# Row selection for a graph layer: two of five halvings in PSUM, a copy by ACT, three halvings in SBUF

**Trace summary.** How to read it: one execution, slowest core, us unless ns; L and a number is a source line. 1 busy time by engine, 2 the same in 40 slices (tenths; PEclk the granted TensorE clock), 3 DMA queues, 4 the chain that set the end, 5 groups by cost and what they waited for, 6 DMA issues and landing times. The chain is left out here.

```text
span 3900.2 us, 45561 instructions
## 1 busy us (share of the span) xinstructions
PE 3053.0 (78%) x14002; PEld 2376.9 (61%) x14002; DVE 2801.8 (72%) x6306; ACT 1878.2 (48%) x5233; POOL 2610.5 (67%) x2312
## 2 busy tenths in 40 slices
PE   5899898989548888826889999999999999796000
PEld 4677676767437666624468777777777777575000
DVE  5798686767526565538966788888888878687267
ACT  3666766565425555506744444444544444342012
POOL 3577777777425454447767777777777777777584
PEclk9999999999768888858899999999999999898555
DMA  2000000011011111031111223333233323232632
GB/s 89 9 22 28 19 22 19 22 30 28 27 34 37 34 36 32 21 80 28 15 62 48 67 68 84 82 83 85 65 91 83 92 52 85 64 80 46 125 117 74
DMA packets 189696, 213.17 MB, mean 55 GB/s; under 512 B 127364, under 2 KB 158675, under 8 KB 181939
## 3 DMA queue, kind: packets, MB, share of 16 engines
q10 hardware_dynamic: 23328, 121.12, 8.7%
q1 hardware_dynamic: 114386, 73.40, 7.3%
q0 software_dynamic: 51776, 16.27, 5.2%
HBM read 120.45 MB, written 70.01 MB: 49 GB/s over the span
## 5 line engine op out<-in xcount | busy, mean ns | idle before, releaser
L1295 POOL DMA_INDIRECT gathered<-scratch_node_src,gather_index x1352 | 1325.8, 981 | 426.6 <-issue 411.9
L1390 PE MATMUL rows_ps<-table_plane,window_hot 128*128 128x512 f32 x5568 | 1347.7, 400 | 100.5 <-DVE picked_rows L1681 83.3
L1390 PEld LDWEIGHTS rows_ps<-table_plane,window_hot 128*128 128x128 f32 x5568 | 1051.1, 191 | 393.2 <-issue 147.5
L303 PE MATMUL conv_out<-conv_in,w_conv 128*128 128x512 f32 x3600 | 901.4, 414 | 177.8 <-DVE conv_in L174 128.2
L303 PEld LDWEIGHTS conv_out<-conv_in,w_conv 128*128 128x128 f32 x3600 | 703.7, 196 | 375.1 <-issue 151.4
L1679 DVE COPY_PREDICATED rows_ps<-window_bits,rows_ps 128x512 f32<-128x512 int32 (+4 forms) x1740 | 637.4, 366 | 49.8 <-PE rows_ps L1390 1.9
L1457 ACT ACTIVATE near_squared<-source_rows,window_rows 128x256 f32<-128x256 f32 x696 | 315.7, 502 | 632.7 <-PE rows_ps L1390 618.2
L206 DVE TENSOR_TENSOR keys<-keys 128x1024 f32<-128x1024 f32 x232 | 332.2, 1473 | 40.5 <-DMA keys<-keys 37.6
L1664 DVE TENSOR_SCALAR window_hot<-source_rows,window_rows 128x256 fp32r<-128x256 f32 x696 | 225.1, 364 | 106.6 <-PE rows_ps L1390 106.2
L1460 ACT ACTIVATE window_hot<-near_squared,one_column 128x512 fp32r<-128x512 f32 x348 | 251.7, 723 | 11.3
L375 ACT ACTIVATE relu<-relu,stat 128x128 f32<-128x128 f32 (+1 forms) x384 | 158.5, 504 | 169.7 <-POOL stat L446 169.7
(11 more groups left out here) (336 smaller groups left out, 4733.8 us busy)
## 6 DMA issues: line engine op xcount, KB each, us to landing
source_rows<-scratch_src_rows ACTq DMA_DIRECT2D x29, 1536.0 KB
scratch_edge_state<-state ACTq DMA_DIRECT2D x32, 768.0 KB
gathered<-scratch_node_src,gather_index POOLq DMA_INDIRECT x1352
scratch_expert_out<-expert_out ACTq DMA_DIRECT2D x16, 1024.0 KB, 4.0
x_raw<-in_x_dram ACTq DMA_DIRECT2D x16, 768.0 KB, 4.2
ring<-gathered SPq DMA_DIRECT2D x29, 400.0 KB, 3.1
scratch_res<-normed ACTq DMA_DIRECT2D x16, 512.0 KB, 2.6
res_group<-scratch_res SPq DMA_DIRECT2D x16, 512.0 KB
```

The source lines that it names most:

```text
L303: m = nc.tensor.matmul(out[:, bank, :].rearrange("p (b j) -> p b j", j=J), wt(a), src[par][:, b, :, dd, kh:kh + J], start=(i == 0 and q == ...
L1295: pool.indirect_dma_start(stage[par][:, f, :], None, d["node_src"], off(ap=idx[par][:, f:f + 1], axis=0))\
L1390: m = mm(gps[b % 2][:, t, :], pick_hot[b % 2][:, k, 128 * t:128 * t + 128], planes[plane][:, k, :, :].rearrange("p h c -> p (h c)"), start ...
```

**Timings so far.**

| what | value |
|---|---|
| median of 3 runs | 3906.92 us (3900.62 to 3912.79) |
| the profiled execution | 3902.04 us, span 3900.2 us |
| busy PE, DVE, ACT, POOL | 3053.0, 2801.8, 1878.2, 2610.5 us |
| matmuls of the picking, L1390 | 5568, 1347.7 us busy |
| predicated copies, L1679 | 1740, 637.4 us busy |
| fetches by POOL, L1295 | 1352, 1325.8 us busy |

**Computes.**

```python
h = (x_flat @ W_gat).reshape(M, HEADS, NUM_EXPERTS)          # M = 16384 nodes, 4 x 4 values each
src, dst = edge_index (262144 edges) and one loop per node
a_src = (h * att_src).sum(-1)
a_dst = (h * att_dst).sum(-1)
e = leaky_relu(a_src[src] + a_dst[dst], 0.2)
ee = exp(e - segment_max(e, dst)[dst])
alpha = ee / (segment_sum(ee, dst)[dst] + 1e-16)
agg = segment_sum(h[src] * alpha[:, :, None], dst) + b_gat
scores = layernorm(agg).reshape(M, HEADS, NUM_EXPERTS).mean(1)
# softmax over the two best experts, then the experts' MLPs on x, weighted
```

**Modification.** Of the five halvings DVE does two in PSUM (512 and 256 values for two edges each). ACT then copies the remaining quarter, 128 values for each edge, to a new SBUF buffer `quarter`, and that copy frees the PSUM buffer. When six batches (twelve columns) are there, DVE does the three smaller halvings in SBUF on twelve columns at once, and places those columns; so there are two placings a chunk and not one. The picking loop of DVE gets one more step at its end. To make room, the ring has seven chunks and not eight, and five small buffers of the ranking ahead of this stage are views of `quarter`.

```diff
@@ -1077,7 +1077,7 @@
 
 CW = 64
 CHUNKS = EP // CW
-RING = 8
+RING = 7
 ALL_DMA = 3
 PEC = 24
 DMAC = CW - PEC
@@ -1144,8 +1144,8 @@
         stage = [n.sb(f"gathered{i}", [128, CW, CH]) for i in range(2)]
         ring = n.sb("ring", [128, RING * CW, CH])
         bits = [n.sb(f"window_bits{i}", [128, 5, PEC], I32) for i in range(2)]
-        picked = n.sb("picked_rows", [128, PEC, 16])
-        scored = n.sb("picked_scores", [128, PEC, 16])
+        quarter = n.sb("quarter_rows", [128, PEC, 128])
+        scored = n.sb("picked_scores", [128, PEC // 2, 16])
         zg = n.sb("zT_in", [128, PC])
         w1e = n.sb("w_expert1", [128, EXPERTS, 128])
         w2e = n.sb("w_expert2", [128, EXPERTS, LAT])
@@ -1153,14 +1153,14 @@
         b2e = n.sb("b_expert2", [128, EXPERTS * LAT])
         hid = n.sb("expert_hidden", [128, 2 * EXPERTS, PC])
         ye = n.sb("expert_out", [128, GB, EXPERTS * LAT])
-        base = n.sb("rows_before", [128, 128])
-        part = n.sb("ranks_in_row", [128, 2, 128])
         last_of = n.sb("last_destination", [128, 1 + EP // 64])
         row_weight = n.sb("row_weight", [128, 1], BF16)
         rows_le = [n.sb(f"rows_not_above{i}", [128, RANKED], F32R) for i in range(2)]
-        endf = n.sb("end_float", [128, 128])
-        startf = n.sb("start_float", [128, 128])
-        none = n.sb("no_edges", [128, 128])
+        base = quarter[:, 0, :]
+        part = quarter[:, 1:3, :]
+        endf = quarter[:, 3, :]
+        startf = quarter[:, 4, :]
+        none = quarter[:, 5, :]
         near = [n.sb(f"near_squared{i}", [128, 2, 128 * BT]) for i in range(2)]
         start_i = n.sb("start_index", [128, 128], U32)
         dst_first = n.sb("first_destination", [128, 1], U32)
@@ -1383,7 +1383,7 @@
                 at = batch(c, b)
                 pe.wait_ge(S("hot_ready"), at + 1)
                 pe.wait_ge(S("hot_near"), at + 1)
-                after(pe, S("picked"), at - 1)
+                after(pe, S("quarter"), at - 1)
                 for t in range(BT):
                     for k in range(KS):
                         for plane in range(2):
@@ -1398,7 +1398,7 @@
                     if q is not None:
                         experts(q // 8, q % 8)
 
-            pe.wait_ge(S("picked"), batch(CHUNKS, 0))
+            pe.wait_ge(S("quarter"), batch(CHUNKS, 0))
             pe.wait_ge(S("join_in"), 2)
             pe.wait_ge(S("join_m"), 1)
             for k in range(2):
@@ -1502,6 +1502,13 @@
                     if SCAN_AT.get((s, 0)) == slot + 2:
                         starts(s, s % 2)
 
+            def evacuate(at):
+
+                c, b = ALL_DMA + at // NB, at % NB
+                act.wait_ge(S("halved"), 2 * at + 2)
+                after(act, S("placed"), 4 * (c - ALL_DMA - 1) + 2 * (b // (NB // 2)) + 2)
+                act.activation(quarter[:, BT * b:BT * (b + 1), :], gps[b % 2][:, :, 0:128], ACT.Copy).then_inc(S("quarter"), 1)
+
             rows_of_sources(ALL_DMA)
             rows_of_sources(ALL_DMA + 1)
             make_hot(ALL_DMA, 0)
@@ -1516,11 +1523,14 @@
                     else:
                         make_hot(c, b + 1)
                     scan_steps(at)
+                    if at:
+                        evacuate(at - 1)
                     q = expert_step(at)
                     if q is not None:
                         experts(q // 8, q % 8)
                         if q % 8 == 0 and q:
                             store_y(q // 8 - 1)
+            evacuate(SLOTS - 1)
             for s in range(CHUNKS - 2, CHUNKS):
                 starts(s, s % 2)
                 weigh(s, s % 2)
@@ -1671,23 +1681,31 @@
                 if b == 0:
                     dve.wait_ge(S("bits"), 5 * (c - ALL_DMA) + 5)
                 rows = gps[b % 2]
-                for j in range(5):
+                for j in range(2):
                     w = 16 << (4 - j)
                     if j:
-                        dve.wait_ge(S("halved"), 5 * at + j)
+                        dve.wait_ge(S("halved"), 2 * at + 1)
                     mask = bits[par][:, 4 - j, BT * b:BT * (b + 1)].unsqueeze(2).broadcast_to([128, BT, w])
                     v.copy_predicated(rows[:, :, 0:w], mask, rows[:, :, w:2 * w]).then_inc(S("halved"), 1)
-                dve.wait_ge(S("halved"), 5 * at + 5)
-                v.tensor_copy(picked[:, BT * b:BT * (b + 1), :], rows[:, :, 0:16]).then_inc(S("picked"), 1)
-
-            def place(c, par):
-
+
+            def place(c, par, half):
+
+                n_ = PEC // 2
+                done = 2 * (c - ALL_DMA) + half
                 k = c % RING
-                own = ring[:, k * CW + DMAC:(k + 1) * CW, :]
-                dve.wait_ge(S("picked"), batch(c, NB))
-                v.tensor_tensor(scored[:, :, :], picked[:, :, :], att[:, :].unsqueeze(1).broadcast_to([128, PEC, 16]), ALU.mult).then_inc(S("scored"), 1)
-                v.tensor_copy(own[:, :, HEADS:], picked[:, :, :]).then_inc(S("placed"), 1)
-                dve.wait_ge(S("scored"), c - (ALL_DMA - 1))
+                own = ring[:, k * CW + DMAC + n_ * half:k * CW + DMAC + n_ * (half + 1), :]
+                mine = quarter[:, n_ * half:n_ * (half + 1), :]
+                dve.wait_ge(S("quarter"), batch(c, (half + 1) * NB // 2))
+                for j in range(3):
+                    w = 16 << (2 - j)
+                    if j:
+                        dve.wait_ge(S("narrowed"), 3 * done + j)
+                    mask = bits[par][:, 2 - j, n_ * half:n_ * (half + 1)].unsqueeze(2).broadcast_to([128, n_, w])
+                    v.copy_predicated(mine[:, :, 0:w], mask, mine[:, :, w:2 * w]).then_inc(S("narrowed"), 1)
+                dve.wait_ge(S("narrowed"), 3 * done + 3)
+                v.tensor_tensor(scored[:, :, :], mine[:, :, 0:16], att[:, :].unsqueeze(1).broadcast_to([128, n_, 16]), ALU.mult).then_inc(S("scored"), 1)
+                v.tensor_copy(own[:, :, HEADS:], mine[:, :, 0:16]).then_inc(S("placed"), 1)
+                dve.wait_ge(S("scored"), done + 1)
                 v.tensor_reduce(own[:, :, 0:HEADS], scored[:, :, :].rearrange("p f (h e) -> p f h e", e=4), AX.X, ALU.add).then_inc(S("placed"), 1)
 
             def spread(c, par, k):
@@ -1705,7 +1723,7 @@
                 g = ring[:, k * CW:(k + 1) * CW, :]
                 dve.wait_ge(S(f"ring{par}"), 8 * (c - par) + 32)
                 if not isinstance(c, int) or c >= ALL_DMA:
-                    dve.wait_ge(S("placed"), 2 * (c - (ALL_DMA - 1)))
+                    dve.wait_ge(S("placed"), 4 * (c - (ALL_DMA - 1)))
                 dve.wait_ge(S("adb"), c + 3)
                 v.tensor_tensor(pre[:, :, :], g[:, :, 0:HEADS].rearrange("p f h -> p h f"), adb[par][:, :, :], ALU.add).then_inc(S("pre"), 1)
                 dve.wait_ge(S("pre"), c + 1)
@@ -1763,11 +1781,12 @@
 
             def picks(slot):
 
-                if slot >= 0:
+                if 0 <= slot < SLOTS:
                     c, b = ALL_DMA + slot // NB, slot % NB
                     pick(c, b, c % 2)
-                    if b == NB - 1:
-                        place(c, c % 2)
+                if slot >= 1 and slot % (NB // 2) == 0:
+                    c, b = ALL_DMA + (slot - 1) // NB, (slot - 1) % NB
+                    place(c, c % 2, 2 * b // NB)
 
             dve.wait_ge(S("starts_cleared"), 64)
             for c in range(ALL_DMA, CHUNKS):
@@ -1782,9 +1801,9 @@
                     q = expert_step(at - 2)
                     if q is not None:
                         experts(q // 8, q % 8)
-            for slot in range(SLOTS - 2, SLOTS):
+            for slot in range(SLOTS - 2, SLOTS + 1):
                 picks(slot)
-                q = expert_step(slot)
+                q = expert_step(slot) if slot < SLOTS else None
                 if q is not None:
                     experts(q // 8, q % 8)
             for s in range(CHUNKS - 2, CHUNKS):
```

**Outcome.** Run time went up by 0.52%.

The changed kernel takes 3923.67 us (median of 15 runs, 3912.06 to 3936.56), the kernel before 3906.92 us in the same comparison (15 runs, 3892.15 to 3918.50); the ratio is 1.0052, 95% interval 1.004 to 1.0064. The range named ahead, 3891 to 3917 us, does not hold it, and "within 0.3%" was the forecast. The profiled execution of after took 3930.74 us.

The account below looks back on a forecast made before the run. The prediction took POOL's unbroken fetches, not the picking, to end the edge stage. DVE's saving and ACT's copy thus summed to 0 us on the path, give or take a few: 3904 us, range 3891 to 3917.

Parts of the forecast that it names:

- within 0.3%: Whole kernel: time within 0.3% of the kernel before, chance 0.78.
- The bound: Edge stage: POOL's 1160 fetches, 1478.6 us without a wait for anybody, end the stage, not the picking.
- The sizes on DVE: DVE's picking in the edge stage: three new SBUF halvings over twelve columns at 941 + 557 + 365 ns, 310 ns a batch.
- that on ACT: ACT in the edge stage: a copy of 256 elements, about 502 ns, 175 us, on an engine half idle.
- The gain of DVE: DVE over 348 batches in the edge stage: about 560 ns gained a batch, 195 us in all.
- 0 us on the path: Edge stage: PE's batches come sooner, the last wait for POOL grows, the end stays; 0 us, give or take a few.
- the strongest way to the other side: POOL's fetches in the edge stage: SBUF halvings stretch each of 1160 by 0.02 us, giving 3927 us.
- slower by over 0.3%: Whole kernel: time over 0.3% longer than the kernel before, chance 0.11.

**Why the prediction missed: DVE's SBUF halvings hold up POOL's fetches.**

**The bound was read rightly.** The prediction said that POOL's unbroken row of fetches ends the edge stage, and not the picking by PE, DVE and ACT. It does. The change took 188 us of busy time off DVE, and the kernel got no faster; DVE's waits for POOL's columns grew from 58.4 to 105.0 us, and its last one stayed at 29.6 us (28.7 before). The larger part of the saved time went into waits of DVE for PE's picking matmuls, 124.5 us before and 312.0 after, which the prediction did not name; yet PE had done its last picking matmul 48.4 us before POOL's last fetch ended (46.5 before). And wherever the last fetch ended, the kernel ended 276.9 to 278.1 us later, in the traces of the kernel before, of the changed kernel and of four variants of them.

**The sizes on DVE were about right, that on ACT too high.** The three halvings over twelve columns were put at 941, 557 and 365 ns and took 1034, 595 and 379. The gain of DVE was put at 195 us and was 188 on the page. ACT's copy was put at 502 ns and took 381.

**The step that failed is "0 us on the path".** The prediction took POOL as an engine that waits for nobody, so that work of DVE could not touch it. It waits for no semaphore, but its instructions are not of fixed length. Moving three of the five halvings from PSUM to SBUF made the 1160 fetches 981 ns long and not 970, and the 128 scatters ahead of them 1011 and not 992. POOL's stretch from first scatter to last fetch grew from 1649.4 to 1664.0 us, 14.6 us, against 16.8 us between the medians (3906.92 and 3923.67 us; ratio 1.0052, interval 1.004 to 1.0064). The prediction did name this as the strongest way to the other side, the new SBUF halvings stretching the fetches, with 0.02 us on each of them and 3927 us, but gave slower by over 0.3% a chance of only 0.11 and put nothing for it into the sum. Measured were 0.011 us on each fetch and 0.019 on each scatter.

**That the halvings are the cause is shown by taking them away.** Without the three halvings in SBUF, and with all the rest of the change (ACT's copy, two placings a chunk, the ring of seven chunks), the fetches took 965 ns and the kernel 3902.51 us, ratio 1.0013 to the kernel before (0.999 to 1.0036). With three reductions of 92% of their length in their place, the same outputs but one SBUF input, the fetches took 966 ns and the kernel 3903.08 us, ratio 1.0008 (0.9988 to 1.0029). So it is neither DVE's time nor its writes into SBUF; what is gone in the reductions is the mask and the second reading from SBUF, and with them the predicated copy as a kind of instruction; these were not taken apart. The ring of seven chunks and the moved buffers alone, put into the kernel before, gave 967 ns and a ratio of 1.0008 (0.9983 to 1.0033).

**How one fetch is delayed can be read in the traces.** A fetch takes 0.94 to 0.95 us when left alone. Take for each fetch the DVE instruction that ran 0.16 us after it began. In the changed kernel that was an SBUF halving for 53 fetches; 42 of them took more than 0.965 us, and the 53 lost 19.0 us together against 0.945 us each. That is the whole difference to the kernel without the halvings (1119.1 us of fetches, and 1137.9 with them). Against the kernel before, the fetches' losses beside all other DVE work fell by 6.0 us, from 28.7 to 22.7, so 13.0 of the 19.0 were left. Of the scatters, 5 met an SBUF halving and were delayed, 2.7 us together. Where the loss was large, the fetch's excess was the time from its start to the end of that halving, less 0.16 us (0.158 to 0.168 in the middle eight tenths). The fetch waits for one DVE instruction to end and then goes on. The 42 had all begun 0.05 us or more after the start of the halving; the other 11 had begun 0.05 us or more ahead of it, and lost nothing. In the kernel before, 435 fetches had that point in a halving in PSUM, and 3 took more than 0.965 us; in the kernel with three reductions in the halvings' place, 89 had it in one of those, and 1 did. The Trainium skill, page SBUF — State Buffer, section "Who interferes with whom", says that a DVE instruction with two SBUF inputs contends with a GpSimd instruction that reads SBUF. This trace agrees: the halvings with mask and data both in SBUF delay the fetches, whose index column lies in SBUF, and those whose data lie in PSUM do not.

**Why so much from 116 us of DVE work** (58 sets of three SBUF halvings, 2.0 us a set): a fetch loses what is left of the one instruction that it meets. The chance to be met grows with the length, and so does the loss, so the cost should go about with the square. As an estimate from the rows, at one fetch every 1.27 us and with fetches that fall evenly, (1034² + 595² + 379²) / (2 x 1270) is about 620 ns a set, 36 us for 58 sets; 19.0 us in the fetches came. With the first 0.2 us of each halving left out, in which no fetch had its point and was delayed, the same estimate is (834² + 395² + 179²) / (2 x 1270), about 350 ns a set and 20 us. The fetches do not fall evenly, though, but at a few places that come again in set after set, so the nearness is in part luck. By this estimate batches of twelve columns save DVE its fixed costs and make the instructions that hurt POOL most. Shorter pieces in SBUF were not tried, so that is not shown.

**Why twice the halvings did not cost twice as much.** With every SBUF halving done twice in a row the fetches took 11.6 us more than in the changed kernel, and not the 25 that were expected; the ratio of 1.006 (1.0034 to 1.0087) can't be told from the changed kernel's. The trace shows why. A set is the halvings of twelve columns, here six in a row, and a fetch's point is again 0.16 us after its start. In 52 of 58 sets three fetches had their point inside the set, but 30.2 of the 30.5 us that they lost lie in the two halvings of 768 elements. A delayed fetch ends about 0.78 us after its release, and the next begins 0.30 us later; for 31 of the 48 fetches that had taken over 1.0 us that was within 0.05 us of the start of another halving, and none of them was held, and for 16 of the other 17 about 0.2 us ahead of one, with the point past the halving before or in its last 0.03 us, where little was left to lose. Of 84 fetches with their point in a halving of 384 or 192 elements, 3 took more than 0.965 us.

**What stays open.** About 1 us of the medians' difference is in no row. Why the other DVE work cost the fetches 6.0 us less than before was not tested; 3.2 us of it lie beside the building of the one-hot columns, and the two traces of the kernel before and of its variant with the ring of seven differ by 3 us. Each kernel's sums are from one trace.

**What to carry to other kernels.**

An engine without a semaphore wait is not thereby independent: where POOL's indirect DMAs end the stage, look at the spread of their durations and at which DVE instruction ran beside the long ones, before work is moved from PSUM to SBUF. Here DVE's reductions with one SBUF input and its halvings with their data in PSUM cost the fetches nothing that shows, and long instructions with two SBUF inputs were paid in POOL's time. And the 188 us saved on DVE, which waits for POOL at the end, were worth nothing, as POOL had no less to do.

**What the runs showed of the hardware that was not expected.**

- Other DVE instructions on SBUF do the same to a fetch, in the kernel before already: of the 50 fetches beside the weighting of rows (TENSOR_TENSOR, two SBUF inputs, 675 ns) 25 were longer than 0.965 us, 5.1 us together, and of 26 beside the score sum (677 ns) 14, 5.2 us together. There the excess is the rest of the instruction less 0.19 us.
- DVE's TENSOR_SCALAR that builds the one-hot columns (365 ns; one SBUF input of full size, and one value a partition from SBUF) does it too: in the kernel before 90 of 154, 6.8 us together. So two SBUF inputs of full size are not the only way. The Trainium skill, page SBUF — State Buffer, section "Who interferes with whom", names copies and TENSOR_SCALAR in a 2-port mode as contending; the rows agree that TENSOR_SCALAR delays the fetches, and show no mode.
- The SBUF halvings cost more than those in PSUM by element: 768 in 1034 ns, 384 in 595 and 192 in 379, about 1.14 ns each, against 1.0 ns each between the PSUM forms of 512 and 256 (685 and 429).
